# Linear attention inside a four-layer kernel: the residual add changes engine, the dense bias is multiplied in another form, two ScalarE steps swap places

### What does this kernel compute?

```python
def _L1_xattn_ref(q, k, v, mask, wq, wk, wv, ln_gamma, ln_beta, dense_w, dense_b):
    qh = _split_heads(_layernorm(q @ wq, ln_gamma, ln_beta))
    kh = _split_heads(_layernorm(k @ wk, ln_gamma, ln_beta))
    vh = _split_heads(_layernorm(v @ wv, ln_gamma, ln_beta))
    q_prime = jax.nn.relu(qh) + EPS_K
    k_prime = (jax.nn.relu(kh) + EPS_K) * em
    kv = jnp.einsum('bhnd,bhne->bhde', k_prime, vh)
    z = 1.0 / (jnp.einsum('bhnd,bhd->bhn', q_prime, k_prime.sum(axis=-2)) + EPS_K)
    att = jnp.einsum('bhnd,bhde,bhn->bhne', q_prime, kv, z)
    out = att.reshape(bsz, -1, D_MODEL) @ dense_w + dense_b
    return _layernorm(out, ln_gamma, ln_beta)
...
x = x + jnp.tanh(g_xattn[0]) * _L0_xattn_ref(_layernorm(x), ctx_1024, ctx_1024)
x = x + jnp.tanh(g_ffn[0]) * _L0_ffn_ref(...)      # switch layer, 16 experts
x = x + jnp.tanh(g_xattn[1]) * _L1_xattn_ref(_layernorm(x), ctx_1024, ctx_1024, ...)
x = x + jnp.tanh(g_ffn[1]) * _L1_ffn_ref(...)      # top-2 of 8 experts
```

### Which lines change?

The last add of `scaled` moves from GpSimd to a VectorE step `finish`, one loop step later. The bias's three parts stay in one partition and are multiplied one by one, each with one row of ones, in place of one product with three rows; the three copies that spread the parts over partitions, with their semaphore, are gone. On ScalarE `apply` now stands ahead of `move_q`.

```diff
-        dbt, dbr, db3 = sb("dbt", [1, 3, D], BF16), sb("dbr", [1, D]), sb("db3", [3, D], BF16)
+        dbt, dbr = sb("dbt", [1, 3, D], BF16), sb("dbr", [1, D])
...
-                e.wait_ge(s_db, 4)
-                for j in range(3):
-                    e.dma_start(db3[j:j + 1, :], dbt[0:1, j, :]).then_inc(s_d3, 16)
...
                     e.tensor_tensor(dn[:, r], dn[:, r], bet[:], ALU.add).then_inc(s_gm, 1)
-                    e.wait_ge(s_gm, 2 * t + 2)
-                    e.tensor_tensor(x_sb[:, t, :], x_sb[:, t, :], dn[:, r], ALU.add).then_inc(s_x2, 1)
...
-                    wait(e, s_d3, 48 if t == 0 else 0)
-                    e.matmul(DN[t % 2], K["onesb"][0:3, :], db3[:], start=False, stop=True).then_inc(s_dd, 1)
+                    for j in range(3):
+                        i = e.matmul(DN[t % 2], K["onesb"][0:1, :], dbt[0:1, j, :], start=False, stop=(j == 2))
+                    i.then_inc(s_dd, 1)
...
                         move_out(i - LAG)
+                    if 0 <= i - 2 < NT:
+                        apply(i - 2)
                     if 0 <= i - 3 < NT:
                         move_q(i - 3)
-                    if 0 <= i - 2 < NT:
-                        apply(i - 2)
...
+                def finish(t):
+                    e.wait_ge(s_gm, 2 * t + 2)
+                    e.tensor_tensor(x_sb[:, t, :], x_sb[:, t, :], dn[:, t % 2, :], ALU.add).then_inc(s_x2, 1)
...
                         divide(i - 4)
+                    if 0 <= i - LAG - 2 < NT:
+                        finish(i - LAG - 2)
```

More of the change, by code:

```diff
@@ L1607, in linear_attention @@
         s_mi = [sem(f"c_mi{i}") for i in range(4)]
-        s_vq, s_sq, s_s2, s_d3 = sem("c_vq"), sem("c_sq"), sem("c_s2"), sem("c_d3")
+        s_vq, s_sq, s_s2 = sem("c_vq"), sem("c_sq"), sem("c_s2")
         (s_cst, s_gb, s_db, s_kv, s_bd, s_ad, s_tx, s_xe, s_u, s_bn, s_rc, s_ap, s_qt, s_qe, s_rl, s_at, s_z, s_an, s_ot, s_oe,
```

### What does the profiler show before the change?

How to read it: one execution, slowest core, us unless ns; L and a number is a source line. 1 busy time by engine, 2 the same in 40 slices (tenths; PEclk the granted TensorE clock), 3 DMA queues, 4 the chain that set the end, 5 groups by cost and what they waited for, 6 DMA issues and landing times. The chain is left out here.

```text
span 816.1 us, 16541 instructions
## 1 busy us (share of the span) xinstructions
PE 731.5 (90%) x5303; PEld 606.4 (74%) x5303; DVE 368.1 (45%) x1075; ACT 320.1 (39%) x860; POOL 349.4 (43%) x469
## 2 busy tenths in 40 slices
PE   5768999998699999996999875699999999999994
PEld 2446766666385899995877653599999999999994
DVE  3366777777425755441788857121122211222211
ACT  3315666666604333331366630223332233332231
POOL 5133333332204565442458731535544455544332
PEclk9968999999958999998799987999999999999998
DMA  4964566664494699951254535436653443355311
GB/s 142 211 140 93 119 121 129 122 128 100 136 352 150 206 378 366 346 175 58 71 78 75 126 130 169 114 97 179 186 136 68 105 109 60 54 148 118 86 23 13
DMA packets 146930, 114.60 MB, mean 140 GB/s; under 512 B 50562, under 2 KB 138285, under 8 KB 146859
## 3 DMA queue, kind: packets, MB, share of 16 engines
q1 hardware_dynamic: 136586, 100.59, 45.3%
q0 software_dynamic: 10272, 13.13, 7.8%
HBM read 153.02 MB, written 24.40 MB: 217 GB/s over the span
## 5 line engine op out<-in xcount | busy, mean ns | idle before, releaser
L1021 ACT ACTIVATE e_hT<-e_HP,e_col 128x128 f32<-128x128 f32 x312 | 89.2, 369 | 190.1 <-PE e_HP L985 165.9
L985 PEld LDWEIGHTS e_HP<-e_rT,w_up 128*128 128x128 f32 x1248 | 145.5, 192 | 3.4 <-issue 1.2
L985 PE MATMUL e_HP<-e_rT,w_up 128*128 128x128 f32 x1248 | 146.3, 275 | 1.5 <-issue 1.4
L997 PE MATMUL e_Y<-w_down,e_hT 128*128 128x256 f32 x624 | 142.6, 382 | 0.4 <-issue 0.4
L997 PEld LDWEIGHTS e_Y<-w_down,e_hT 128*128 128x128 f32 x624 | 116.7, 192 | 15.9 <-issue 1.3
L1078 POOL DMA_INDIRECT out<-e_yo,d_table x39 | 63.1, 1619 | 130.2 <-DVE e_yo L1046 115.9
L1043 DVE TENSOR_TENSOR e_yo<-e_Y,e_b2b 128x256 f32<-128x256 f32 x39 | 16.6, 424 | 222.3 <-PE e_Y L997 222.3
L423 DVE TENSOR_REDUCE a_nm<-S 128x2 f32<-128x512 f32 x128 | 83.4, 683 | 45.0 <-PE S L490 44.3
L327 ACT ACTIVATE a_pexp<-S 128x1024 f32<-128x1024 f32 x64 | 64.8, 1017 | 31.1 <-PE S L508 30.5
L808 PEld LDWEIGHTS e_HP<-e_rT,w_up 128*128 128x128 f32 x512 | 59.5, 192 | 3.3 <-issue 2.6
L808 PE MATMUL e_HP<-e_rT,w_up 128*128 128x128 f32 x512 | 60.0, 275 | 2.1 <-issue 2.1
(11 more groups left out here) (328 smaller groups left out, 1246.3 us busy)
## 6 DMA issues: line engine op xcount, KB each, us to landing
w_up<-L_ffn_w_in SPq DMA_DIRECT2D x39, 1024.0 KB
w_down<-L_ffn_w_in SPq DMA_DIRECT2D x39, 1024.0 KB
w_up<-L_ffn_W_in SPq DMA_DIRECT2D x16, 1024.0 KB
w_down<-L_ffn_W_in SPq DMA_DIRECT2D x16, 1024.0 KB
e_b2b<-L_ffn_b_in SPq DMA_DIRECT2D x55, 128.0 KB
scr<-a_parts SPq DMA_DIRECT2D x51, 128.0 KB
a_q<-scr SPq DMA_DIRECT2D x17, 192.0 KB
a_k<-scr SPq DMA_DIRECT2D x17, 192.0 KB
```

Of the source, the lines that this page charges most:

```text
L985: i = e.matmul(HP[r][:, j, :], w1[:, n % WR, k, P * j:P * j + P], rT[:, r, k, :], start=(k == 0), stop=(k == 1))
L997: i = e.matmul(Y[r][:, 0:D], hT[:, r, j, :], w2[:, n % WR, j, :], start=(j == 0), stop=(j == NJ - 1))
L1021: i = e.activation(hT[:, r, j, :], HP[r][:, j, :], ACT.Gelu, bias=col[:, n % 4, j:j + 1])
```

### What were the times without the change?

| what | value |
|---|---|
| median of 3 runs | 804.13 us (803.9 to 817.78) |
| the profiled execution | 817.78 us, span 816.1 us, mean granted TensorE clock 0.946 |
| busy share of the whole span | PE 90%, PEld 74%, DVE 45%, POOL 43%, ACT 39% |
| dense products L1764, first to last | 417.5 to 474.5 us |
| one step of the loop near 440 us | 3.64 us (`move_q`, L1836, starts at 437.65 and at 441.29) |

### What was predicted before the run?

The prediction took a ring of waits between engines to bound the kernel, lengthened by the swap: about +6 us over nine steps (9 to 17), perhaps +1 us earlier, little in the tail, giving 810.5 us, between 803.0 and 815.5.

### Did it help?

New time over old: 1.0109, so slower.

| | before | changed |
|---|---|---|
| median of 21 runs | 805.62 us (799.46 to 817.78) | 813.65 us (808.11 to 820.49) |
| ratio, 95% interval | | 1.0109 (1.0085 to 1.0134), about 9 us longer |
| profiled execution, its span | 817.78 us, 816.1 us | 819.22 us, 817.5 us |
| one step of the loop, middle of the dense products | 3.64 us | 4.10 us |

The ratio leaves out executions over 1.5% longer than the fastest of the same kernel, which is why it is not quite the quotient of the medians. The spans of the two profiled executions differ by 1.4 us only: the first was the longest execution of the kernel before. The stage itself tells more. I take it from the start of VectorE's first add of the expert's output to the start of its last `normalise`. The kernel before was traced a second time on its own (801.04 us), and both traces are used.

What follows compares the result with a forecast made beforehand.

Steps and rivals of the forecast that it cites:

- What sets the step is a ring: Near 440 us, kernel before: attend, turn_q, move_q, rectified and the next attend set the 3.64 us step, not one engine's load.
- its other side: Strongest way to a faster kernel: VectorE's operations shorten, move_q hardly waits, GpSimd's relief shortens the step 0.3 us; about 801 us.
- the short ring: Kernel before, near 440 us: attend, turn_q, move_q, rectified, next attend, with move_q needing nothing from VectorE's reciprocal; 3.64 us a step.
- Predicted 4.3 us a step: Dense-product steps: with apply first, a longer ring from bias product through reciprocal closes over two steps in 8.6 us, against 3.64 each.
- its opposite case: VectorE's operations shorten as GpSimd runs less beside them, so the reciprocal comes early and move_q hardly waits; about 801 us.
- `rectified` 1.5 us later: Near 440 us: with apply first, move_q starts near 442.8 and rectified 1.5 us later than before.
- Earlier steps may give +1 us: Steps ahead of those with the dense product may together add 1 us.
- The predicted 6 us for the nine steps with everything in them: Steps 9 to 17, holding the whole longer ring: 0.7 us more in each, about +6 us.
- The tail changes little: Last steps of the loop: little change, since the tail's add only changes engine; no size given.
- the bias products add 0.3 us to its two steps: Longer ring over two steps: two more small products on PE add 0.3 us to the 8.6 us.
- The estimate that VectorE would need 4.0 us a step with the new add: Near 440 us: VectorE, with 0.2 us a step left, gains an add estimated at 0.55 us, needing about 4.0 us alone.
- The total: Whole kernel: 810.5 us, between 803.0 and 815.5; within 2% 0.96, slower by over 2% 0.03, faster by over 2% 0.01.

### Why was the prediction right in size and direction and wrong in its account?

**The main cause.** The changed kernel is about 9 us slower, ratio 1.0109 (1.0085 to 1.0134), because rings of waits between the engines got longer, not because an engine has too much to do: in an 8 us stretch VectorE's busy time fell from 7.62 to 6.73 us and TensorE's from 7.52 to 7.18 us while the step of the loop grew from 3.64 to 4.10 us. In the kernel as changed, the ring that binds is the one that the swap of `apply` and `move_q` on ScalarE closes: bias product, VectorE's statistics and reciprocal, `apply`, `move_q`, `rectified` on GpSimd, attend and TensorE's following work to the bias product two steps on, 8.2 us for two steps. With the swap alone on the kernel before, the step was 4.10 us and the kernel took 1.0109 (1.0067 to 1.0152) of before's time. A second ring of nearly the same length lies behind it: with only the swap undone the step in the middle of the dense products was still 4.08 us.

**"What sets the step is a ring" through attend, `move_q` and `rectified`: not in the kernel before.** There GpSimd ran its four operations one behind the other without waiting for any engine, 1.07 + 0.73 + 0.73 + 0.79 us and about 0.08 us behind each, which is the 3.64 us. Taking its add away could give back little, since other waits stood close behind: even with gamma and beta left out as well the step was 3.57 us. The 0.3 us of relief that the prediction allowed on its other side was not there.

**The swap makes the short ring a long one: right, and mis-sized.** Predicted 4.3 us a step, measured 4.10. The term that was off is bias product to reciprocal: taken as 2.9 us from the trace of before, it was 2.47 us (435.78 to 438.25), since VectorE's two-input add on the way fell from 1.04 to 0.47 us. GpSimd still ran beside it, but VectorE's add now came first, and GpSimd's addition of beta was held instead (0.93 us in place of 0.73). The prediction named this shortening only for its opposite case. Its "`rectified` 1.5 us later" is a slip that the sum does not use: `move_q` from 442.8 would end at 443.6, 1.2 us behind the old start of `rectified` at 442.41.

**"Earlier steps may give +1 us": too small.** The stage lost 2.9 us up to the end of the first bias product. It is the swap's: with it alone this part grew by 2.6 us, with only the swap undone by 0.2. One early step went from 3.18 to 4.09 us, the next three from 3.15 to between 3.29 and 3.40, and the one after them from 4.97 to 6.16. The predicted 6 us for the nine steps with everything in them was in turn too large; the twelve intervals after the first bias product gave 4.7 us.

**"The tail changes little": nearly.** Each of the last steps took 3.92 us against 3.70: three one-row bias products take 0.50 us where one three-row product took 0.28.

**The step that failed: that the swap makes the loss, the bias products add 0.3 us to its two steps, and the add would weigh only by VectorE's load.** Either of the other two edits, alone on the kernel before, also gave a step of 4.08 us, and the whole change with only the swap undone gave 4.08 us too. The reason is a second ring that the prediction did not see. A VectorE operation of one column with two SBUF inputs (it joins the two variances of the queries' layer norm) takes 0.16 us, but is held to the end of GpSimd's multiplication by gamma or addition of beta when one is already running. On ScalarE `root` waits for it, `move_out` stands behind `root`, and the next dense product waits for `move_out`. Before, it came just as gamma ended, about 0.1 us ahead of beta (all 16 took 158 to 164 ns). With the bias alone it came 0.30 us and with the add alone 0.07 us after beta had started, and took 0.44 and 0.67 us. With the add alone and GpSimd's gamma and beta operations left out, it took 0.16 us and the step 3.57 us. With the swap undone and `move_out` put ahead of `root`, the step was 3.80 us though the operation still took 0.55 us. With `move_out` ahead of `root` but the swap kept, the step was 4.16 us. The Trainium skill's page "SBUF — State Buffer", section "Who interferes with whom", states such a lock between the two engines, against any GpSimd instruction that reads SBUF. The ends of the held operation and of gamma or beta agree with it within 0.03 us; `rectified`, with one SBUF input, held neither VectorE operation that ran inside it from 0.25 us after its start on (0.16 and 0.48 us).

**The estimate that VectorE would need 4.0 us a step with the new add: wrong in its price and its reasoning.** The add was put at 0.55 us from a half-wide form and took 0.44; the other add gave back 0.57 us; and with the same VectorE work but GpSimd's gamma and beta left out the step was 3.57 us. That the add alone gave 4.08 us, near this figure, is a coincidence.

**The total** of 810.5 us against a median of 813.65 came out near in part by luck, since errors offset one another: steps with the dense product too dear, early steps and tail too cheap. (Its terms, 804.13 + 6 + 1, give 811; the last half microsecond is not accounted for.) The costs of the three edits don't add up either: alone they lengthen the stage by 6.1 (swap), 4.0 (bias) and 2.1 us (add), together by 7.9, since of two rings in the same step only the longer one counts.

**Open.** With the swap undone the stage is 4 us shorter than with it, yet the timed ratio was 1.0153 (1.0102 to 1.0204), not lower than the full change's; there were four runs of it, from 805.93 to 819.14 us. The clock accounts for most of this. At equal mean granted clock this kernel is the faster of the two: 805.93 against 809.07 and 809.77 us at 0.971, 814.23 against 815.33 and 818.56 at 0.956, 817.33 against 820.14 at 0.950. Three of its four runs lay at 0.956 or under, and only 6 of the 37 of the changed kernel. Why is not shown. Of the ten kept traces the clock fell within the dense products of two only, and both are of kernels with the add and the bias products but without the swap; whether that order of work brings it on was not tested. The kernel with the add alone and without gamma and beta, shortest in its step, took 815.03 us in its one execution, at a clock of 0.946, so single times say little here. The stage times of the parts come from one trace each.

### What carries over to other kernels?

Look first for an engine that never waits: its own work is the step, and what lies just behind it decides what relief is worth. Where several engines run one loop in lock step, list the rings through every in-order queue and their lengths; a swap of two independent operations on one engine can join two short rings into a long one, and engines that look less busy afterwards are the sign of it. A tuned loop can rest on an operation that just fits into a gap of another engine: look for operations whose duration is the same every time where their neighbour's isn't, since an edit that moves them may cost more than its own work. Before adding up what edits cost alone, ask whether they lengthen the same step.

### What did the runs show of the hardware?

- A VectorE operation of a single column, 0.16 us by itself, took up to 0.67 us beside a GpSimd operation with two SBUF inputs, and ended within 0.03 us of it in all runs where it was held; so how long it is held depends on when it comes (0.07 us after GpSimd's start 0.67 us, 0.30 us after it 0.44 us). Beside a GpSimd operation of 1.07 us with one SBUF input it took 0.30 us when it came 0.12 us after that one's start, and 0.16 us from 0.25 us after it on. The reverse holds too: GpSimd's addition of beta took 0.93 us in place of 0.73 when VectorE's two-input add had started first.
- Three one-row products of 256 columns cost TensorE 0.22 us more than one three-row product, and 0.21 us without a weight load appeared behind their weight loads, ahead of the next; the 0.33 us ahead of the first was there in either form.
- In the run with the swap undone and `move_out` first, the granted clock was 1.00 with TensorE busy 4.27 of 5 us (436 to 441 us), then 0.66 in the next 5 us, and 0.50, the 1.2 GHz level, from 458 to 470 us. There a tail step took 6.38 us where it takes 3.92 at full clock. The last nine steps took 46.7 us, against 36.9 with the swap undone alone (its one low-clock step corrected): about 10 us in one execution, more than the whole change costs.
